# Cross-attention of a small transformer block: keys projected from the raw context, scores over 64 contracted rows, the factor 1/16 in the queries, probability copies on ScalarE

## The chip, the cores and the metric

The kernel runs on one core of one Trainium2 chip. The metric is the device time of one execution in microseconds. Of the kernel before there are three timed runs (415.55, 417.0 and 420.4 us, median 417.0) and one profiled execution, on which all rows below rest. Engines are named as in the profile: PE is TensorE (PEld its weight loads), DVE VectorE, ACT ScalarE, POOL GpSimd, SP SyncE, which here only issues DMA transfers.

## What is computed

Sixteen sequences of 64 queries with 256 features attend, in 8 heads of 32, to a context of 256 rows each. Then follow a causal self-attention and a feed-forward layer with 8 experts. The change touches only the first of the three:

```python
Qn = _layernorm(Q, pre_g, pre_b)          # Q is the layer norm of x
Kn = _layernorm(K, pre_g, pre_b)          # K and V are the context
q = (Qn @ Wq).reshape(B, Lq, H, HD)
k = (Kn @ Wk).reshape(B, Lk, H, HD)
v = (V @ Wv).reshape(B, Lk, H, HD)
scores = jnp.einsum('bqhd,bkhd->bhqk', q, k) / TEMP      # TEMP = 16
scores = jnp.clip(scores, -10000.0, 10000.0)
A = jax.nn.softmax(scores, axis=-1)
O = jnp.einsum('bhqk,bkhd->bqhd', A, v).reshape(B, Lq, D)
O = _layernorm(O, ln_g, ln_b)
O = O + jax.nn.gelu(O @ Wo, approximate=False)
```

The result is added to x.

## The kernel before

**Tiling.** Two sequences form a pair: 128 query rows, 512 context rows. There are 8 pairs (`PAIRS`, `NT`), and each pass of `xattn_step(n, ...)` finishes the attention of pair n while it prepares keys, values and queries of pair n + 1 and, with `ahead`, the context statistics of pair n + 2. `schedule` writes out steps 0, 1, 6 and 7 and loops over 2 to 5. `proj` is false in step 7, `post` is false in step 0, and `ahead` is false in steps 6 and 7. Behind the stage come eight steps of the self-attention, a search for the expert limits, and eight experts. Those stages use other functions and are not touched.

**Order.** There is no planner. Each engine has its own program, written out by hand, and executes it strictly in order; engines wait for each other by semaphores (`wait_ge`, `at_least`). What stands behind a waiting instruction on the same engine waits with it.

**Per step on TensorE** (L464): scores in four groups of two heads (`scores`, L413), where the queries lie in a block form `bdq` with 128 contracted rows of which 32 are not zero, and where the two sequences of the pair use the two halves of the array's columns; transposes of the normalised context (`z_transpose`, L367) and of the normalised queries; values of the next pair from the raw transposed context in three fp32r products of high and low halves (`keys_values`, L355, which despite its name makes values only); four groups of probability transposes (`prob_transpose`); two key projections in full fp32 from the normalised context `zT` (`key_project`, L381); query and output projection; and the product with the values.

**Per step on the others.** VectorE clips scores and takes their maxima (`row_max`), copies one half of the transposed context with its affine factors (`evac_z`), two of the four probability groups (`evac_probT`), and the queries into `bdq` in four pieces (`evac_q`), takes the context statistics (`ctx_stats`), and normalises (`query`, `z_out`). ScalarE has the exponentials, the other half of the context, the other two probability groups, the copies of keys and values, and the rounding of the raw context to its high half (`ctx_high`). GpSimd has, in this order in each step: the power -1/2 for the output's deviation (`rstd_out`), the output's affine factors (`norm_out`), then `z_ctx(n + 2)`, which waits for the context statistics, takes the power and normalises the context in four instructions, and last `ctx_low(n + 2)`, the low half of the transposed context, for which `keys_values(n + 2)` waits on TensorE (`cl_set`). SyncE's queue loads the context pair by pair (`load_pair`, L272), in both layouts.

**Start.** TensorE keeps its clock with 18 matmuls on zeros, then makes values, transposes, keys and queries of pair 0, and the first scores follow.

## Time and profile before

| | before |
|---|---|
| timed runs, us | 415.55, 417.0, 420.4 |
| profiled execution, us | 417.4 |
| its span, us | 415.5 |
| mean granted TensorE clock | 0.925 |
| busy share PE / DVE / ACT / POOL | 84% / 71% / 51% / 51% |

The span runs from the first to the last instruction. The granted clock is the share of full speed that TensorE was given: 1.00 is 2.4 GHz and 0.50 is 1.2 GHz. The busy time of a matmul includes its way through the pipeline, so consecutive matmuls overlap in the record and the distance between their starts is what each adds. A full fp32 matmul shows as two records, an fp32r matmul or a transpose as one. The cross-attention fills the first 172 us.

### The profile page before, as it was taken

Reading aid. Unit: us, or ns where it says so; the run is one execution under the profiler, and the core shown is the slowest. Engines: PE = TensorE matmul, PEld = TensorE weight load, DVE = VectorE, ACT = ScalarE, POOL = GpSimd, SP = SyncE. Lnnn points to the kernel's source line nnn. Section 1 sums busy time; section 2 is a strip of 40 time slices with the busy share of each in tenths; the row PEclk is TensorE's granted clock in tenths of the full one; section 3 lists DMA queues with packets and bytes.
Section 4 is the critical chain, followed back from the end, with each engine's and each line's share of the span. In section 5 each row is a group of like instructions: output and inputs, shape, how many; then the busy total and the mean of one; then the engine's idle time right before and its main releaser. Section 6 shows DMA issues by size and latency. Waiting matters only on the chain.

```text
span 415.5 us, 8791 instructions
## 1 busy us (share of the span) xinstructions
PE 350.2 (84%) x3015; PEld 273.4 (66%) x3015; DVE 296.9 (71%) x798; ACT 212.3 (51%) x418; POOL 209.8 (51%) x236
## 2 busy tenths in 40 slices
PE   5779699999999989889999994106898998989993
PEld 2646567767686756556666652103798997979992
DVE  3548988787877778888889874985686575674550
ACT  2136354544655834646454445400288784883760
POOL 3475835445254524334444421732639977777722
PEclk9799999999999999999999999555699998996998
DMA  8830113031600000480000001020408676765222
GB/s 253 278 91 13 52 50 103 2 103 52 181 0 0 0 2 2 151 280 28 28 25 25 25 27 50 3 101 13 139 18 250 172 213 176 194 199 137 39 25 25
DMA packets 28078, 36.62 MB, mean 88 GB/s; under 512 B 2448, under 2 KB 23440, under 8 KB 28048
## 3 DMA queue, kind: packets, MB, share of 16 engines
q1 hardware_dynamic: 24976, 32.03, 24.4%
q0 software_dynamic: 3072, 4.20, 5.6%
q8 instruction: 18, 0.29, 0.3%
q14 instruction: 12, 0.10, 0.1%
HBM read 32.03 MB, written 4.19 MB: 87 GB/s over the span
## 4 chain that ended last, share of the span: by engine, by line
PE 54%; DVE 16%; DMA 11%; ACT 7%; issue 6%; POOL 4%; POOLq 1%; SPq 0%; DVEq 0%; ACTq 0%
PE bank L419 6%; DMA ex<-h_dram,tok 6%; PE bank L387 5%; DMA out<-y,tok_out 4%; PE bank L545 3%; PE bank L528 3%; PE bank L444 3%; PE bank L362 3%; PE bank L717 3%; DVE over L1012 2%; PE bank L718 2%; PE bank L719 2%; PE bank L430 2%; PE bank L363 2%; PE bank L364 2%
## 5 line engine op out<-in xcount | busy, mean ns | idle before, releaser
L1339 ACT ACTIVATE hid_h<-bank,b 128x256 fp32r<-128x256 f32 x64 | 32.5, 508 | 36.1 <-PE bank L704 36.0
L1551 POOL TENSOR_TENSOR w_l<-shared,w_h 128x512 fp32r<-128x512 f32 x32 | 43.3, 1699 | 0.0
L1082 DVE TENSOR_TENSOR hid_l<-bank,hid_h 128x512 fp32r<-128x512 f32 x32 | 22.1, 691 | 27.6 <-ACT bank L1340 27.6
L1533 POOL DMA_INDIRECT ex<-h_dram,tok x16 | 23.5, 1470 | 34.1 <-issue 16.5
L717 PE MATMUL bank<-w_h,hid_h 128*128 128x256 f32 x128 | 38.7, 302 | 0.4 <-DVE hid_l L1082 0.3
L1144 ACT ACTIVATE arena<-arena,nmx 128x256 f32<-128x256 f32 x64 | 29.1, 503 | 19.1 <-DVE nmx L794 18.8
L1482 POOL TENSOR_TENSOR arena<-skT,head_rows 128x512 f32<-128x512 f32 x16 | 20.3, 1291 | 34.9 <-ACT sqT L1237 34.9
L718 PE MATMUL bank<-w_l,hid_h 128*128 128x256 f32 x128 | 37.8, 295 | 0.0
L719 PE MATMUL bank<-w_h,hid_l 128*128 128x256 f32 x128 | 37.7, 294 | 0.0
L702 PE MATMUL bank<-exT_h,w_h 128*128 128x256 f32 x128 | 37.2, 290 | 0.2 <-DVE exT_l L1075 0.2
L703 PE MATMUL bank<-exT_l,w_h 128*128 128x256 f32 x128 | 37.0, 289 | 0.0
L704 PE MATMUL bank<-exT_h,w_l 128*128 128x256 f32 x128 | 37.0, 289 | 0.0
L1544 POOL DMA_INDIRECT out<-y,tok_out x16 | 25.4, 1585 | 19.9 <-ACT y L1324 17.5
L419 PE MATMUL bank<-shared,bdq 128*64 128x256 f32 x256 | 32.8, 388 | 2.8 <-DVE bdq L783 2.0
L387 PE MATMUL bank<-shared,wk 128*128 128x512 f32 x64 | 31.8, 622 | 1.2 <-DVE shared L777 1.2
L1340 ACT ACTIVATE bank<-bank,b 128x256 f32<-128x256 f32 x64 | 30.9, 482 | 0.0
L791 DVE TENSOR_SCALAR arena<-bank 128x512 f32<-128x512 f32 x32 | 22.0, 687 | 8.7 <-PE bank L419 8.4
L717 PEld LDWEIGHTS bank<-w_h,hid_h 128*128 128x128 f32 x128 | 26.0, 203 | 0.8 <-DVE hid_l L1082 0.5
L718 PEld LDWEIGHTS bank<-w_l,hid_h 128*128 128x128 f32 x128 | 26.1, 204 | 0.0
L719 PEld LDWEIGHTS bank<-w_h,hid_l 128*128 128x128 f32 x128 | 26.1, 204 | 0.0
L702 PEld LDWEIGHTS bank<-exT_h,w_h 128*128 128x128 f32 x128 | 25.3, 198 | 1.1 <-DVE exT_l L1075 1.1
L362 PE MATMUL bank<-wv_h,ctxT_h 128*128 128x256 f32 x64 | 20.2, 316 | 6.3 <-DVE ctxT_l L826 3.9
(226 smaller groups left out, 988.0 us busy)
## 6 DMA issues: line engine op xcount, KB each, us to landing
shared<-in_w SPq DMA_DIRECT2D x16, 1024.0 KB, 7.4
shared<-in_ctx SPq DMA_DIRECT2D x8, 512.0 KB, 3.6
shared<-in_ctxT SPq DMA_DIRECT2D x8, 512.0 KB, 4.2
b<-in_b SPq DMA_DIRECT2D x8, 128.0 KB, 4.0
out<-x SPq DMA_DIRECT2D x8, 128.0 KB, 1.7
h_dram<-hh SPq DMA_DIRECT2D x8, 128.0 KB, 1.7
arena<-in_x SPq DMA_DIRECT2D x1, 768.0 KB, 8.5
sw<-in_sw SPq DMA_DIRECT2D x1, 768.0 KB, 5.6
```

What stands on the lines that cost most here:

```text
L362: mm(to, ctxT_h[:, c, keys], wv_h[:, c, :], start=(c == 0), stop=False)
L387: last = mm(R[g][:, :], wk[:, c, g * P:(g + 1) * P], zT[:, c, :], start=(c == 0), stop=(c == DK - 1))
L419: last = mm(S[p % 2][64 * b:64 * b + 64, j * SK:(j + 1) * SK], bdq[:, h // 4, h % 4, 64 * b:64 * b + 64], kT[:, h // 4, b * SK:(b + 1) * S ...
L702: mm(to, w1_h[u][:, c, cols], exT_h[:, c, :], start=(c == 0), stop=False)
L703: mm(to, w1_h[u][:, c, cols], exT_l[:, c, :], start=False, stop=False)
L704: last = mm(to, w1_l[u][:, c, cols], exT_h[:, c, :], start=False, stop=(c == DK - 1))
L717: mm(to, hid_h[:, f, cols], w2_h[u][:, f, :], start=(f == 0), stop=False)
L718: mm(to, hid_h[:, f, cols], w2_l[u][:, f, :], start=False, stop=False)
L719: last = mm(to, hid_l[:, f, cols], w2_h[u][:, f, :], start=False, stop=(f == FC - 1))
L1339: a.activation(hid_h[:, f, :], features, ACT.Gelu, bias=bias)
L1340: last = a.activation(features, features, ACT.Gelu, bias=bias)
L1551: last = g.tensor_tensor(w1_l[u][:, :, cols], w1[u][:, :, cols], w1_h[u][:, :, cols].bitcast(FP32), ALU.subtract)
```

## The change

Five things change together.

1. **Keys from raw context.** The layer norm of the context is moved behind the projection. Once at the start, `key_weights` scales the key weights by `pre_g`, subtracts their mean over the features (a matmul with a matrix of 1/256), splits the result into a high and a low fp32r half, and makes a bias per key feature from `pre_b`. Per pair, `key_project` then multiplies the raw transposed context by these halves in three fp32r products; `scale_k` on VectorE multiplies by the reciprocal deviation of each context row, and ScalarE adds the bias (`evac_k`). The transposes of the normalised context, their copies, and the normalisation on GpSimd go away.
2. **Reciprocal deviations by way of DRAM.** They are 512 numbers that are needed along the free axis in every partition. GpSimd's `key_rstd` takes the power, SyncE's queue writes them to DRAM and reads them back to all partitions (`spread_rstd`). `scale_k` waits for that read.
3. **Scores over 64 rows.** `bdq` holds two heads in two blocks of 64 columns, so that a matmul contracts 64 rows and gives 128 output rows; the two halves of the rows write to different banks. Eight matmuls in two groups replace sixteen in four.
4. **1/16 in the queries.** `evac_q` scales by a column that is 1/16 or 0 by head, in two instructions, and `row_max` negates in the reduction.
5. **Who does what, and when.** All four probability copies are ScalarE's. GpSimd normalises the output (`zo`). On VectorE `ctx_stats(n + 2)` stands behind `evac_q(n + 1)` and `query(n + 2)`. On ScalarE `ctx_high(n + 2)` waits for the key projections, which now read the same tile, and stands ahead of `evac_wo`. On TensorE both halves of the values come before the second group of scores.

```diff
+            def spread_rstd(m, u):
+                sp.wait_ge(rstd_set, m + 1)
+                alone(sp)
+                sp.dma_start(rstd_dram[bass.ds(m, 1), :].rearrange("a (p k) -> p (a k)", p=P), c_rstd[u][:, :]).then_inc(rstd_sent, 16)
+                at_least(sp, k_set, 2 * m - 2)
+                sp.wait_ge(rstd_sent, 16 * m + 16)
+                alone(sp)
+                sp.dma_start(rstd_rows[u], rstd_dram[bass.ds(m, 1), :].to_broadcast([P, 2 * SK])).then_inc(rstd_in[u], 16)
...
             with sp.Fori(0, 3) as i:
                 load_pair(2 * i + 2, 0)
+                spread_rstd(2 * i + 1, 1)
                 load_pair(2 * i + 3, 1)
+                spread_rstd(2 * i + 2, 0)
+            spread_rstd(PAIRS - 1, 1)
...
+            def key_weights():
+                pe.wait_ge(mean_set, 1)
+                pe.wait_ge(wkg_set, 1)
                 for c in range(DK):
-                    for k in range(4):
-                        last = tr(R[c][:, k * P:(k + 1) * P], zN[u][:, k, c * P:(c + 1) * P], ident[:, :])
-                    last.then_inc(zT_mm, 1)
+                    last = mm(S[0][:, 0:D], mean_w[:, :], wkg[:, c, :], start=(c == 0), stop=(c == DK - 1))
+                last.then_inc(wkm_mm, 1)
+                for g in range(2):
+                    for c in range(DK):
+                        last = mm(S[1][:, g:g + 1], wk[:, c, g * P:(g + 1) * P], preb[:, c:c + 1], start=(c == 0), stop=(c == DK - 1))
+                last.then_inc(wkm_mm, 1)
...
                 pe.wait_ge(v_set, 2 * m + g + 1)
+                cols = slice(g * P, (g + 1) * P)
                 for c in range(DK):
-                    last = mm(R[g][:, :], wk[:, c, g * P:(g + 1) * P], zT[:, c, :], start=(c == 0), stop=(c == DK - 1))
+                    mm(R[g][:, :], wk_h[:, c, cols], ctxT_h[:, c, :], start=(c == 0), stop=False)
+                    mm(R[g][:, :], wk_h[:, c, cols], ctxT_l[:, c, :], start=False, stop=False)
+                    last = mm(R[g][:, :], wk_l[:, c, cols], ctxT_h[:, c, :], start=False, stop=(c == DK - 1))
                 last.then_inc(k_mm, 1)
...
-            def scores(n, p):
-                at_least(pe, max_step, 12 * n + 3 * p - 5)
-                for j in range(2):
-                    h = 2 * p + j
-                    for b in range(2):
-                        last = mm(S[p % 2][64 * b:64 * b + 64, j * SK:(j + 1) * SK],
-                                  bdq[:, h // 4, h % 4, 64 * b:64 * b + 64], kT[:, h // 4, b * SK:(b + 1) * SK],
+            def scores(n, g):
+                at_least(pe, max_step, 8 * n + 4 * g - 1)
+                for b in range(2):
+                    for r in range(2):
+                        rows = slice(64 * r, 64 * r + 64)
+                        last = mm(S[r][:, b * SK:(b + 1) * SK], bdq[rows, g, b, :], kT[rows, g, b * SK:(b + 1) * SK],
                                   start=True, stop=True)
-                last.then_inc(s_mm, 1)
+                        if b == 1:
+                            last.then_inc(s_mm, 1)
...
                 scores(n, 0)
-                scores(n, 1)
                 if proj:
                     at_least(pe, wo_set, n - 1, 1)
-                    z_transpose(n + 1, w)
                     zq_transpose(n + 1)
-                    pe.wait_ge(zTa_set, n + 2)
                     keys_values(n + 1, 0)
+                    keys_values(n + 1, 1)
                 else:
                     pe.wait_ge(sw_in, SW_ALL)
                     pe.wait_ge(aconst_set, ACONST)
                     pe.wait_ge(wo_set, n)
                     z1_transpose(0)
-                scores(n, 2)
-                if proj:
-                    pe.wait_ge(zTv_set, n + 2)
-                    keys_values(n + 1, 1)
-                else:
                     qk_project(0)
-                scores(n, 3)
+                scores(n, 1)
...
+            def scale_k(m, u, turn, g):
+                dve.wait_ge(k_mm, 2 * m + g + 1)
+                if g == 0:
+                    dve.wait_ge(rstd_in[u], 16 * turn)
+                v.tensor_tensor(kT[:, g, :], R[g][:, :], rstd_rows[u], ALU.mult).then_inc(kr_set, 1)
+            def key_weights():
+                for c in range(DK):
+                    last = v.tensor_scalar(wkg[:, c, :], wk[:, c, :], preg[:, c:c + 1], None, ALU.mult)
+                last.then_inc(wkg_set, 1)
+                dve.wait_ge(wkg_set, 1)
+                dve.wait_ge(wkm_mm, 1)
+                v.tensor_tensor(wkc[:, :, :], wkg[:, :, :],
+                                S[0][:, 0:D].rearrange("p (a n) -> p a n", a=1).to_broadcast([P, DK, D]),
+                                ALU.subtract).then_inc(wkc_set, 1)
+                dve.wait_ge(wkm_mm, 2)
+                v.tensor_copy(kb[:, :], S[1][:, 0:2]).then_inc(kb_set, 1)
+                dve.wait_ge(wkh_set, 1)
+                v.tensor_tensor(wk_l[:, :, :], wkc[:, :, :], wk_h[:, :, :].bitcast(FP32), ALU.subtract).then_inc(wkl_set, 1)
             def evac_q(m):
                 dve.wait_ge(q_mm, m + 1)
-                for j in range(4):
-                    last = v.tensor_copy(bdq[32 * j:32 * j + 32, :, j, :],
-                                         X[32 * j:32 * j + 32, 0:D].rearrange("p (g n) -> p g n", g=2))
+                for j in range(2):
+                    last = v.tensor_scalar(bdq[:, :, :, 64 * j:64 * j + 64],
+                                           X[:, 0:D].rearrange("p (g b n) -> p g b n", g=2, b=2),
+                                           head_scale[:, j:j + 1], None, ALU.mult)
                 last.then_inc(q_set, 1)
...
             def xattn_step(n, u, load, proj, post, ahead, second):
                 row_max(n, 0)
-                if proj:
-                    evac_z(n + 1)
                 row_max(n, 1)
-                if post:
-                    z_out(n - 1)
                 row_max(n, 2)
                 row_max(n, 3)
-                evac_probT(n, 0)
+                if proj:
+                    scale_k(n + 1, 1 - u, load, 0)
+                    scale_k(n + 1, 1 - u, load, 1)
                 if not post:
                     dve.wait_ge(x_in, 16)
                     query_stats(2, PAIRS, 3)
-                if ahead:
-                    ctx_stats(n + 2, u, load + 1 - u)
-                elif proj:
+                if proj and not ahead:
                     residual(0)
                     z_attn(0)
                     residual(1)
                 if post:
                     evac_onT(n - 1)
-                evac_probT(n, 2)
                 if proj:
                     evac_q(n + 1)
                     if not post:
                         dve.wait_ge(x_rr_set, 2)
                     if ahead:
                         query(n + 2)
+                        ctx_stats(n + 2, u, load + 1 - u)
...
             def evac_k(m, g):
-                act.wait_ge(k_mm, 2 * m + g + 1)
-                a.copy(kT[:, g, :], R[g][:, :]).then_inc(k_set, 1)
-            def evac_z(m):
-                act.wait_ge(zT_mm, 2 * m + 1)
-                a.activation(zT[:, 0, :], R[0][:, :], ACT.Identity, bias=preb[:, 0:1], scale=preg[:, 0:1]).then_inc(zTa_set, 1)
+                act.wait_ge(kr_set, 2 * m + g + 1)
+                a.activation(kT[:, g, :], kT[:, g, :], ACT.Identity, bias=kb[:, g:g + 1]).then_inc(k_set, 1)
...
+                at_least(act, k_mm, 2 * m)
...
                 exps(n, 1)
                 if not proj:
                     evac_sq(0)
+                if proj:
+                    evac_v(n + 1, 1 - u, 1)
+                evac_probT(n, 0)
                 exps(n, 2)
-                if proj:
-                    evac_v(n + 1, 1 - u, 1)
+                evac_probT(n, 1)
                 exps(n, 3)
                 if proj:
                     evac_k(n + 1, 0)
-                evac_probT(n, 1)
+                evac_probT(n, 2)
+                evac_probT(n, 3)
                 if proj:
                     evac_k(n + 1, 1)
-                evac_probT(n, 3)
+                if ahead:
+                    ctx_high(n + 2, u, load + 1 - u)
                 if post:
                     evac_wo(n - 1, R[0] if proj else X)
-                if ahead:
-                    ctx_high(n + 2, u, load + 1 - u)
...
-            def z_ctx(m, u):
+            def key_rstd(m, u):
                 pool.wait_ge(cstat_set, m + 1)
-                link(g.tensor_tensor(c_rstd[:, :], c_veps[:, :], minus_half[:, 0:4], ALU.pow), p_step, m + 1)
-                at_least(pool, zT_mm, 2 * m - 2)
-                alone(pool)
-                for k in range(4):
-                    last = g.tensor_scalar(zN[u][:, k, :], ctxN[u][:, k, :], c_negmean[:, k:k + 1], c_rstd[:, k:k + 1],
-                                           ALU.add, ALU.mult)
-                last.then_inc(z_set, 1)
+                at_least(pool, rstd_sent, 16 * m - 16)
+                g.tensor_tensor(c_rstd[u][:, :], c_veps[:, :], minus_half[:, 0:4], ALU.pow).then_inc(rstd_set, 1)
...
-                g.tensor_tensor(o_rstd[:, :], o_veps[:, :], minus_half[:, 0:1], ALU.pow).then_inc(ro_set, 1)
+                link(g.tensor_tensor(o_rstd[:, :], o_veps[:, :], minus_half[:, 0:1], ALU.pow), ro_set, n + 1)
+                alone(pool)
+                link(g.tensor_scalar(zo[:, :], o_n[:, :], o_negmean[:, :], o_rstd[:, :], ALU.add, ALU.mult), zo_set, n + 1)
...
                 if ahead:
-                    z_ctx(n + 2, u)
+                    key_rstd(n + 2, u)
                     ctx_low(n + 2, u)
```

## Rows read from the trace of the kernel before

**Rows 1.** The chain of waits, one steady step: start us, length us, what

```profile
65.52 1.75 PE bank L419 x16
...
68.73 0.39 PE bank L362
...
70.42 1.01 PE bank L419 x8
...
74.06 0.59 PE bank L430 x4
74.65 1.72 PE bank L387 x4
...
83.36 1.75 PE bank L419 x16
```

**Rows 2.** The same chain, start and landmarks of the stage

```profile
18.81 3.60 PE bank L387 x4
...
27.26 1.95 PE bank L419 x16
...
50.92 0.36 PE bank L362
...
140.26 0.39 PE bank L362
```

**Rows 3.** Timeline of VectorE: start us, length us, engine, line, operation, tiles, wait

```profile
12.17 0.16 DVE L819 TENSOR_SCALAR x_v<-x_mv 128x2 f32<-128x2 f32 x1
...
60.94 0.42 DVE L803 COPY onT<-bank 128x256 f32<-128x256 f32 x1 [0.35 <-PE bank L404]
...
62.71 1.72 DVE L783 COPY bdq<-bank 32x256 f32<-32x256 f32 x4 [0.64 <-PE bank L397]
64.46 0.41 DVE L772 TENSOR_SCALAR zq<-arena,x_negmean,x_rr 128x256 f32<-128x256 f32 x1
...
76.24 1.39 DVE L761 BATCH_NORM_STATS2 c_stats<-shared 128x6 f32<-128x256 f32 x4
...
78.27 0.16 DVE L767 TENSOR_SCALAR c_veps<-c_mv 128x4 f32<-128x4 f32 x1
...
172.31 0.14 DVE L881 TENSOR_SCALAR o_veps<-o_mv 128x1 f32<-128x1 f32 x1
```

**Rows 4.** Timeline of TensorE

```profile
61.61 1.06 PE L397 MATMUL bank<-zqT,wq 128*128 128x128 f32 x8
...
71.58 0.28 PE L363 MATMUL bank<-wv_l,ctxT_h 128*128 128x256 f32 x1
...
72.77 0.28 PE L364 MATMUL bank<-wv_h,ctxT_l 128*128 128x256 f32 x1
```

**Rows 5.** Costliest groups: busy us, mean ns of one, idle before and its releaser

```profile
L791 DVE TENSOR_SCALAR arena<-bank 128x512 f32<-128x512 f32 x32 | 22.0, 687 | 8.7 <-PE bank L419 8.4
```

**Rows 6.** DMA issues: size of each, median us from issue to landing

```profile
shared<-in_ctx SPq DMA_DIRECT2D x8, 512.0 KB, 3.6
...
h_dram<-hh SPq DMA_DIRECT2D x8, 128.0 KB, 1.7
```

**Rows 7.** Timeline of GpSimd

```profile
60.67 1.03 POOL L1365 TENSOR_TENSOR c_rstd<-c_veps,minus_half 128x4 f32<-128x4 f32 x1 [4.88 <-DVE c_veps L767]
...
64.97 2.37 POOL L1375 TENSOR_TENSOR ctxT_l<-shared,ctxT_h 128x1024 fp32r<-128x1024 f32 x1 [0.88 <-ACT ctxT_h L1180]
```

**Rows 8.** Timeline of TensorE, instructions after long waits (wait in brackets)

```profile
11.26 0.36 PE L362 MATMUL bank<-wv_h,ctxT_h 128*128 128x256 f32 x1 [3.92 <-DVE ctxT_l L826]
...
254.95 0.44 PE L575 MATMUL bank<-ident,hh 128*128 128x128 f32 x2 [2.19 <-DVE hh L954]
...
344.43 0.44 PE L690 MATMUL bank<-ident,ex 128*128 128x128 f32 x2 [2.38 <-DMA ex<-h_dram,tok]
...
374.77 0.69 PE L690 MATMUL bank<-ident,ex 128*128 128x128 f32 x2 [2.75 <-DMA ex<-h_dram,tok]
```

**Rows 9.** Stretches: length, busy of each engine, then granted clock (0.50), DMA, GB/s

```profile
346.70:350.00 3.30, 3.30 (x18) 3.30 (x17) 2.63 (x5) 0.49 (x1) 2.44 (x2) 0.50 0.44 128
374.00:380.50 6.50, 5.73 (x37) 5.50 (x38) 4.55 (x12) 3.17 (x2) 5.03 (x4) 0.50 0.67 177
```

More of the change, by code:

```diff
@@ L1185, in xattn_first @@
                 ctx_high(0, 0, 1)
+                act.wait_ge(wkc_set, 1)
+                a.copy(wk_h[:, :, :], wkc[:, :, :]).then_inc(wkh_set, 1)
                 evac_v(0, 0, 0)
                 evac_v(0, 0, 1)
[L1188 to L1189 removed]
+                evac_zq(0)
+                act.wait_ge(kb_set, 1)
                 evac_k(0, 0)
```

113 lines of the change are left out of this document (53 added, 60 removed).

## The prediction

> **What bounds the kernel now.** I read the chain of waits first. Between 65.52 and 83.36 us it is one steady step of the cross-attention, 17.84 us long, and nearly every piece of it is TensorE's [rows 1]: the first scores (1.75 for 16 records), the rest of the scores in groups of eight at 1.01, transposes of four at 0.59 where the step enters them, key projections at 1.72 for four records. The one piece of another engine stands ahead of 68.73, where the value projections wait for ScalarE's copy of the transposed context. So TensorE is full in this stage, and work taken from it should shorten the step, unless another loop through the engines is nearly as long. That is the question here. The landmarks of the stage come from the same chain and VectorE's timeline: first scores at 27.26, value projections of pair 2 at 50.92 and of pair 7 at 140.26 [rows 2], the last statistics of an output ready at 172.31 [rows 3]. From 50.92 to 140.26 there are five intervals of 17.87.
>
> Then I read the timelines of the other engines for the durations of what is moved, and TensorE's long waits together with the granted clock.
>
> **What TensorE loses.** Scores: 32 records become 16, in two groups of eight. Such a group takes 1.01 [rows 1], so 2.0 instead of 3.8 us. The eight transposes of the context go (about 0.9), and with them the wait for ScalarE. The key projection of one group is four records of 512 columns in 1.72 now and becomes six fp32r matmuls of 512 columns. No row has that shape; the 256-column ones follow each other at 0.119 (71.58 to 72.77 is ten of them [rows 4]). Twice that for each is 1.43 as the upper end; the same columns without the share that does not grow with columns give about 1.30. I take 1.35. TensorE's sum per step is then 17.8 less 1.8, 0.9, 0.8 and the 0.7 of waits, about 13.6.
>
> The pairing of scores is the first unknown. Before, two matmuls share the array by columns, and 8 records take 1.01; unpaired they would take four times 0.43 (the key projection's 512 columns per record, halved twice), 1.7 to 1.85. After, they share it by rows. I take 1.01, the nearest row, which has the same array split in two, and keep 1.85 as the other end. The Trainium skill, TensorEngine Tiling (Array Packing), Key Properties, says that different tiles run their loads and matmuls in parallel, and under its gotchas that row tiles must go to different banks, as these do; by it a group stays near 1.0, by the other end it would be 1.85, and no row here shows a row tile.
>
> **What the other engines get.** VectorE: four clips of 0.69 with maxima as long (1.4 each [rows 5]), two scalings of keys from PSUM (0.65 each), the copy of onT 0.42, two scaled query copies instead of four (1.72 for four, so about 0.8), the query normalisation 0.41, the context statistics from 76.24 to 78.43, less the small negation, 2.1 [rows 3], and the output statistics, about 1.6 as now: 12.6 us. ScalarE gets two more probability copies, loses one context copy, and has about 10.6. GpSimd loses four normalisations and gains one of 256 columns: about 7. None of these fills 17 us. The third instruction of each maximum, which applied -1/16, goes as well and stood beside TensorE's work: zero. The two transfers of the reciprocal deviations (a write that lands in about 1.7, a read, which I bound by the 3.6 of a load twice as large, two issues [rows 6]) take about 6 us after their power, and their reader comes about 8.4 us after it: hidden in the steady steps, with 2.4 us to spare.
>
> **The loop that is new.** The statistics of pair n+2 move behind the query copy on VectorE. On GpSimd the power waits for these statistics, and the low half of the transposed context (2.37 us) is queued behind the power, although its own input is ready earlier: ScalarE's rounding, which now waits for the key projections, ends some 4 us after them, the power some 6.5 after. The value projections of the next step wait for that low half. Before, the statistics came right after the probability copies, the normalisations on GpSimd filled the time, and the low half ended at 67.34, before TensorE asked. After, starting from the value projections of pair n+1: 24 matmuls 2.85; scores 1.01; transposes 0.59; keys 1.35; transposes 0.44; keys 1.35; their end 0.2; the scaling before the copy of onT 0.65; onT 0.42; to TensorE 0.15; query projection with its end 1.1 (61.61 [rows 4] until VectorE starts at 62.71 [rows 3]); query copies 0.8; query normalisation 0.36; statistics 2.1; to GpSimd 0.1; power 1.03 and low half 2.37 [rows 7]; to TensorE 0.15. Sum 17.0 us, against 17.87: only 0.85 per step is gained of the 4 us that TensorE saves. The rest becomes an idle stretch: after the value projections start, TensorE is done with the next first scores and the query transposes at 14.0, and so waits 3.0 us in every step.
>
> **The terms, clock unchanged.** (a) Start: TensorE begins with the mean of the weights once VectorE has scaled them, after the query statistics that end at 12.33 [rows 3], so near 13.2; its work to the end of the first query projection is about 7.9 us at full clock and up to 11.3 with twice 1.7 us lost (below), then the query copies and issue, 1.2. First scores between 22.3 and 25.7, and the reciprocals, whose write queues behind the loads still landing, can hold them to 27. I take 24.3 for 27.26: minus 3.0. (b) In the first two steps the low half of pair 2 now also waits for query normalisation and statistics after the chain on GpSimd, in place of the four normalisations: 25.1 instead of 23.66 from the first scores, plus 1.4. (c) Five intervals: 5 x -0.85, minus 4.2. (d) From the last value projections to 172.31: two probability copies leave VectorE in each step, but the residuals still stand ahead of onT there: minus 0.6, between -2 and +1.5. Together minus 6.4. The profiled execution took 417.4 with a span of 415.5 (1.9 around it), so 411.0; the median shown is 417.0, 0.4 below it. The later stages are the same code and count as zero.
>
> **(e) The clock.** That idle stretch has a price that the sum so far leaves out. TensorE's waits of 3.92 (before 11.26), 2.38 (before 344.43) and 2.75 (before 374.77) [rows 8] were each followed or overlapped by a stretch at the lower level, 1.2 instead of 2.4 GHz: the granted clock is 0.50 in the stretches of [rows 9], 3.3 us long after the second wait and 6.5 after the third. One of 2.19 (before 254.95) was followed by no fall until another wait. So a fall takes 1.7 us of TensorE's progress, or 3.3 where it is the long one; four key records took 3.60 at the lower level at 18.81 [rows 2] against 1.72, 1.9 lost. After the change the wait of 3.0 us lies right before the 7.9 us of the loop in which TensorE is the one waited for, so the loss is on the path. There are six such waits (pair 2, there even near 8 us, to pair 7), and the two at the end of the stage weigh less. Bounds: none falls, 0; all six twice, 20. Nearest rows: each over 2.3 us fell. Where the wait lies differs between steps, so I let two of six escape or cost nothing: four times 1.7, plus 6.8. Total 417.4 - 6.4 + 6.8 = 417.8, written 418.
>
> **The rivals.**
> Forecast, 0.42: the step becomes GpSimd's and VectorE's loop, and the clock gives back what is won. 414 to 422.
> Clock holds, 0.23: for it speaks that the wait of 2.19 brought no fall by itself; against it the three long waits of [rows 8]. Result 411, between 407 and 414.
> Slower, 0.23: the same idle stretch before the value projections is followed by a fall in every step, and in one or two of them it is the long one of [rows 9]. It decides from about seven times 1.7: 7 x 1.7 = 11.9, so 417.4 - 6.4 + 11.9 = 423, and nine give 426.
> Scores not paired, 0.08: +0.84 in the loop and as much beside it; five intervals and the ends cost about 7, and the wait stays, so with the falls 424, without any 418.
> The engines that empty PSUM set the step, 0.04: this needs the low half on time. VectorE's 12.6 plus its wait for the query projection gives about 13.7 per step, five times 4.2 less, near 393. The Trainium skill, TensorEngine Tiling (Array Packing), PSUM Bottleneck, warns that after a faster TensorE the copies out of PSUM may become the limit; by its rule the time would be this one, and the order of GpSimd's queue speaks against it.
>
> **The numbers.** Predicted 418. The range leaves out the PSUM case, the lower part of the clock-holds case and the worst falls: 409 to 425. A measurement here tells about 1% from no change, that is 413 to 421. Faster: 0.17 of clock holds, 0.04, and 0.07 of the forecast's lower end, 0.28. Slower: 0.20, 0.06 and 0.08, 0.34. Same 0.38.
>
> **What would show it.** After: in the chain of a steady step, statistics on VectorE, power and low half on GpSimd right before the value projections, with TensorE idle about 3 us there; a step near 17.0 where the clock is 1.00 and near 18.7 where it fell; eight score records in about 1.0; a group of keys in about 1.35; the scaling of keys not released by a DMA. The prediction is wrong if the low half is ready before TensorE asks, if the granted clock stays at 1.00 throughout the stage, or if a score group takes 1.7 or more.

## The result

The changed kernel takes 418.5 us (median of 12 runs, 415.72 to 426.65), the kernel before 416.19 (12 runs, 410.82 to 420.49). The ratio is 1.0088 with a 95% interval of 1.0051 to 1.0126: 0.9% slower, a small loss that the interval sets apart from no change. It lies inside the range of 409 to 425 and 0.5 us from the forecast of 418. Runs of one kernel differ mainly in how often the lower clock was granted, and the ratios leave out runs far above the fastest of the same kernel. The profiled execution of the changed kernel took 420.58 us (span 418.9), that of the kernel before 417.4 (span 415.5).

The busy time of the engines, from the page of the changed kernel:

```profile
PE 332.7 (79%) x2867; PEld 277.0 (66%) x2867; DVE 270.8 (65%) x732; ACT 218.2 (52%) x427; POOL 194.2 (46%) x216
```

TensorE went from 84% to 79% and the span did not shrink: what TensorE no longer does has become waiting. The chain of waits of the changed kernel over one steady step (start us, length us, what), the counterpart of [rows 1]:

```profile
66.11 2.35 POOL ctxT_l L1399
68.50 0.39 PE bank L387
...
71.64 1.06 PE bank L450 x8
72.70 0.59 PE bank L461 x4
73.29 0.24 PE bank L415
...
77.73 1.14 PE bank L427 x8
78.90 0.14 DVE bdq L823
...
79.69 0.41 DVE zq L795
80.09 1.33 DVE c_stats L785 x4
...
81.98 0.18 DVE c_veps L790
82.39 0.95 issue
83.33 2.36 POOL ctxT_l L1399
85.74 0.38 PE bank L387
```

Where [rows 1] is TensorE nearly throughout, this chain leaves TensorE at 78.87 and comes back at 85.74: query copies, query normalisation and context statistics on VectorE, then GpSimd's queue. The 0.95 of "issue" before the low half is the power in front of it; GpSimd's timeline (the wait in brackets) shows that the low half has no wait of its own, it only stands behind the power, which waited 10 us for the statistics:

```profile
82.34 1.03 POOL L1395 TENSOR_TENSOR c_rstd<-c_veps,minus_half 128x4 f32<-128x4 f32 x1 [10.00 <-DVE c_veps L790]
83.33 2.35 POOL L1399 TENSOR_TENSOR ctxT_l<-shared,ctxT_h 128x1024 fp32r<-128x1024 f32 x1
```

TensorE's waits in the first 170 us, grouped (total us, times, longest):

```profile
PE bank L387 <- POOL ctxT_l L1399: 18.8, 7, 4.8
PE bank L397 <- DVE shared L806: 5.3, 1, 5.3
PE bank L427 <- DVE onT L838: 4.7, 1, 4.7
```

Seven waits for the low half, 2.46 to 2.59 in the steady steps and 4.8 before pair 2, and one of 4.7 for the copy of onT, near the end of the stage. The clock stands in the stretches (length, busy time of PE, PEld, DVE, ACT, POOL, granted clock, DMA share, GB/s). Two steady steps and one late stretch:

```profile
68.50:85.74 17.24, 14.54 (x149) 12.15 (x149) 11.45 (x31) 10.42 (x22) 6.63 (x8) 1.00 0.31 77
85.74:104.43 18.69, 16.06 (x148) 13.49 (x149) 10.95 (x29) 9.74 (x20) 6.60 (x8) 0.91 0.29 72
...
152.00:159.00 7.00, 4.91 (x36) 4.11 (x36) 2.48 (x9) 0.37 (x1) 1.25 (x2) 0.51 0.00 0
```

The same work takes 17.24 at a clock of 1.00 and 18.69 where the clock fell to 1.2 GHz for a while.

**The balance of the two profiled executions.** First scores: 25.59 for 27.26, minus 1.67. From there to the value projections of pair 2: 24.40 for 23.66, plus 0.74. The five steady intervals: 90.33 for 89.34, plus 0.99. From the value projections of pair 7 to the last statistics of an output: 34.50 for 32.05, plus 2.45. All that follows: 245.8 for 245.1, plus 0.7. The sum is 3.2 us, the difference of 420.58 and 417.4.

The table has the landmarks of every kernel's profiled execution: start of the value projections of pair 2, length of the five intervals to pair 7, from there to the last output statistics ("tail"), and what is left of the execution ("rest"). "Lost" sums, over stretches of 1 us within the stage, the part of the clock not granted. The last two columns are medians of all runs.

| kernel | pair 2 | five | tail | rest | lost | median | before beside it |
|---|---|---|---|---|---|---|---|
| before | 50.92 | 89.34 | 32.05 | 245.1 | 3.4 | 416.19 | |
| after | 49.99 | 90.33 | 34.50 | 245.8 | 15.3 | 418.50 | 416.19 |
| e1_warm | 52.66 | 86.10 | 39.35 | 242.1 | 15.4 | 419.45 | 418.67 |
| e2_low_first | 47.82 | 76.04 | 36.05 | 245.3 | 11.9 | 404.37 | 418.67 |
| e3_stats_slot | 49.50 | 76.11 | 33.78 | 245.4 | 13.6 | 402.95 | 418.67 |
| e4_before_late | 51.68 | 118.14 | 33.76 | 250.1 | 22.2 | 452.28 | 418.67 |
| e5_tail | 53.21 | 92.78 | 29.01 | 245.1 | 18.8 | 417.97 | 417.86 |
| e6_warm_tail | 50.24 | 86.02 | 29.02 | 239.5 | 6.8 | 405.01 | 417.86 |
| e7_slot_tail | 50.17 | 76.13 | 28.99 | 247.0 | 12.0 | 402.42 | 417.86 |
| e8_best | 43.29 | 73.97 | 28.99 | 245.3 | 5.1 | 390.73 | 417.86 |
| e9_warm_only | 53.64 | 86.01 | 34.48 | 242.4 | 13.6 | 412.87 | 416.69 |
| e10_row_order | 43.19 | 73.96 | 30.47 | 240.7 | 6.8 | 393.00 | 416.69 |
| e11_warm_start | 44.73 | 73.94 | 29.00 | 247.0 | 5.1 | 393.91 | 416.69 |

Two cautions for reading the table. Behind the stage all kernels execute the same work (e8_best, e10_row_order and e11_warm_start only make some of its constants at another time), and yet the rest lies between 239.5 and 250.1 us; so of a difference of two totals several us can come from there, and the three columns of the stage say more about an edit. And each row has one profiled execution, which can lie some us from the median (e9_warm_only: 416.52 for 412.87), while the medians of the kernel before, taken anew beside each group of kernels, differ by up to 2.5 us.

### The profile page after: what moved, and what is told of

It reads as the page before. It is cut to its first block, busy times and chain, and to the rows that moved or that the text cites. A ratio compares the mean times of both kernels' runs of the same rounds, so it can differ in the third digit from the quotient of the medians.

```text
span 418.9 us, 8447 instructions
## 1 busy us (share of the span) xinstructions
PE 332.7 (79%) x2867; PEld 277.0 (66%) x2867; DVE 270.8 (65%) x732; ACT 218.2 (52%) x427; POOL 194.2 (46%) x216
## 4 chain that ended last, share of the span: by engine, by line
PE 47%; DVE 17%; DMA 11%; issue 10%; ACT 7%; POOL 7%; POOLq 1%; DVEq 0%; SPq 0%; ACTq 0%
DMA ex<-h_dram,tok 6%; POOL ctxT_l L1399 4%; DMA out<-y,tok_out 4%; PE bank L568 3%; PE bank L551 3%; PE bank L740 3%; PE bank L461 3%; PE bank L741 3%; PE bank L742 3%; DVE over L1040 2%; PE bank L387 2%; PE bank L450 2%; PE bank L388 2%; PE bank L389 2%; DVE c_stats L785 2%
## 5 line engine op out<-in xcount | busy, mean ns | idle before, releaser
L740 PE MATMUL bank<-w_h,hid_h 128*128 128x256 f32 x128 | 39.7, 310 | 0.4 <-DVE hid_l L1110 0.3
L1395 POOL TENSOR_TENSOR c_rstd<-c_veps,minus_half 128x4 f32<-128x4 f32 x8 | 8.2, 1029 | 67.2 <-DVE c_veps L790 67.2
L1560 POOL DMA_INDIRECT ex<-h_dram,tok x16 | 22.7, 1417 | 35.9 <-issue 25.7
L741 PE MATMUL bank<-w_l,hid_h 128*128 128x256 f32 x128 | 38.7, 302 | 0.0
L387 PE MATMUL bank<-wv_h,ctxT_h 128*128 128x256 f32 x64 | 21.5, 336 | 18.8 <-POOL ctxT_l L1399 18.8
L387 PEld LDWEIGHTS bank<-wv_h,ctxT_h 128*128 128x128 f32 x64 | 14.7, 230 | 20.7 <-POOL ctxT_l L1399 20.7
L740 PEld LDWEIGHTS bank<-w_h,hid_h 128*128 128x128 f32 x128 | 27.1, 211 | 0.7 <-DVE hid_l L1110 0.5
L741 PEld LDWEIGHTS bank<-w_l,hid_h 128*128 128x128 f32 x128 | 27.2, 212 | 0.0
L742 PEld LDWEIGHTS bank<-w_h,hid_l 128*128 128x128 f32 x128 | 27.1, 212 | 0.0
```

The source lines that it names most:

```text
L387: mm(to, ctxT_h[:, c, keys], wv_h[:, c, :], start=(c == 0), stop=False)
L740: mm(to, hid_h[:, f, cols], w2_h[u][:, f, :], start=(f == 0), stop=False)
L741: mm(to, hid_h[:, f, cols], w2_l[u][:, f, :], start=False, stop=False)
L742: last = mm(to, hid_l[:, f, cols], w2_h[u][:, f, :], start=False, stop=(f == FC - 1))
```

## The experiments

**Is the loop through GpSimd's queue the bound? The low half ahead of the power.**

```diff
-                    key_rstd(n + 2, u)
                     ctx_low(n + 2, u)
+                    key_rstd(n + 2, u)
```

> The changed kernel with one exchange on GpSimd: in each step the low half of the transposed context stands ahead of the power for the key deviations. Theory (the low half is late only because it is queued behind a power that waits for late statistics): the wait before the value projections goes, then the scaling of the keys waits for the read from DRAM (power 1.0, write 1.6, read 5.4 after it), the interval becomes 14.9 us, the clock stays up, and the time falls by 12 to 20 us, near 403. Rival A (the engines that empty PSUM set the step): interval near 16 to 17, time down by less than 6. Rival B (ScalarE's rounding is what comes late): GpSimd waits for it, interval stays 17, time unchanged.

Measured: 404.37 us, ratio 0.9624 [0.9568, 0.9681]. The steady intervals are 14.4 to 15.1 where the clock is 1.00. GpSimd's timeline shows the low half waiting for ScalarE's rounding, as it should, and the waits of other engines between 60 and 130 us show what is late next:

```profile
61.84 2.37 POOL L1399 TENSOR_TENSOR ctxT_l<-shared,ctxT_h 128x1024 fp32r<-128x1024 f32 x1 [6.92 <-ACT ctxT_h L1205]
64.31 1.03 POOL L1395 TENSOR_TENSOR c_rstd<-c_veps,minus_half 128x4 f32<-128x4 f32 x1
```

```profile
DVE shared L802 <- DMA shared<-rstd_dram: 2.7, 4, 0.9
```

Two lines swapped on one engine give 14 us by medians. So the loop that the prediction named is the one that sets the step in the changed kernel. What comes last now is the trip of the reciprocals through DRAM: VectorE waits for it 0.9 us at most, but the chain of waits of this kernel goes round through power, write, read, scaling of the keys, query projection and statistics in every steady step.

**The same loop opened at its other end: the statistics in VectorE's idle place.**

```diff
                 row_max(n, 1)
+                if ahead:
+                    ctx_stats(n + 2, u, load + 1 - u)
                 row_max(n, 2)
...
                         query(n + 2)
-                        ctx_stats(n + 2, u, load + 1 - u)
```

> The changed kernel with the context statistics moved on VectorE from behind the query normalisation to between the second and the third maximum, where VectorE waits 3.4 us for scores in the changed kernel; GpSimd's order is as in the changed kernel. Theory: the power is done long before the low half's input, the wait before the value projections goes, and the read from DRAM is early too; interval 14.9 us, set by VectorE, time down by 14 to 20 us, near 402. Rival A (the engines that empty PSUM set the step at 16 to 17): time down by less than 6. If this and the exchange on GpSimd give the same, the order alone is the cause; if this one is faster by 1 us per step, the DRAM round trip is the next limit there.

Measured: 402.95 us, ratio 0.9587 [0.9532, 0.9642]. One of its steps among the stretches:

```profile
95.79:110.85 15.06, 14.48 (x150) 12.09 (x150) 11.31 (x29) 9.61 (x20) 6.69 (x7) 1.00 0.15 52
```

TensorE is busy for 14.5 of 15.1 us, VectorE for 11.3 and ScalarE for 9.6. With the low half on time the step is close to TensorE's own work again, at 14.9. What holds the last few tenths is looked at with e8_best below.

**What does the new place of the statistics cost by itself?** The kernel before, with this one move of the change:

```diff
-                if ahead:
-                    ctx_stats(n + 2, u, load + 1 - u)
-                elif proj:
+                if proj and not ahead:
                     residual(0)
...
                         query(n + 2)
+                        ctx_stats(n + 2, u, load + 1 - u)
```

> The kernel before with one part of the change alone: on VectorE the context statistics stand behind the query copies and the query normalisation, as in the changed kernel. Theory (late statistics delay power, normalisations and low half on GpSimd): value projections wait in every step, the interval grows from 17.9 to 21.8 us, time up by 20 to 26 us, near 440, more where the clock falls. Rival (this order costs nothing by itself, and the loss of the changed kernel comes from the DRAM round trip or from the new key path): time within 3 us of the kernel before.

Measured: 452.28 us, ratio 1.0765 [1.0706, 1.0824]; the expected 20 to 26 was too little. TensorE's timeline shows a part of the reason: each step waits over 3 us for the normalised context, and the clock falls in every one of these waits, before it ends. Instructions after waits, and a stretch behind the second:

```profile
72.48 1.97 PE L372 MATMUL bank<-ident,shared 128*128 128x128 f32 x8 [3.28 <-POOL shared L1367]
96.15 1.97 PE L372 MATMUL bank<-ident,shared 128*128 128x128 f32 x8 [3.45 <-POOL shared L1367]
119.80 1.97 PE L372 MATMUL bank<-ident,shared 128*128 128x128 f32 x8 [3.16 <-POOL shared L1367]
```

```profile
96.00:103.00 7.00, 6.84 (x32) 5.60 (x33) 2.87 (x7) 3.77 (x8) 4.73 (x6) 0.57 0.43 150
```

A step takes 23.6, 5.8 more than before. Its low-clock stretches are twice as long as those in the changed kernel (3.4 us lost in each step here, 1.7 there). The expected interval was 21.8, so 9 us of the excess are in the five intervals; another 5.0 us against the kernel before lie behind the stage, where the code is the same, and that part is not the move's own. By medians this one move costs the old kernel 34 us; in the changed kernel it costs the 15.5 us that e3 won back. There the step grew from 14.9 to 17.2 or 18.7, here from 17.8 to 23.6. In the old kernel four normalisations and the transposes of the context also stand behind the power, and its clock falls more; how the difference divides between the two was not measured.

**Does the clock take back what the step gains?** The first try put matmuls on zeros, whose output is not used, before the value projections (4 in step 0, 24 in step 1, 10 in each later step):

```diff
                     zq_transpose(n + 1)
+                    keep_clock({0: 4, 1: 24}.get(n, 10) if isinstance(n, int) else 10)
                     keys_values(n + 1, 0)
```

> The changed kernel with matmuls on zeros put on TensorE between the query transposes and the value projections of each step (4 in step 0, 24 in step 1, 10 in the others, 2.2 us at full clock, less than the wait of 2.5 there). Nothing else is changed. Theory (the wait lets the clock fall, and each fall costs about 1.5 us on the path): the granted clock stays at 1.00 from the second step on, every steady interval between value projections is 17.2 us instead of 17.2 or 18.7, and the time is 3 to 6 us below the changed kernel, near 413 to 415. Rival (the falls lie where TensorE is not waited for, or come whatever it does): intervals stay mixed, time within 1 us of the changed kernel.

Measured: 419.45 us, ratio 1.0066 [1.0009, 1.0123]. All five intervals are 17.2, 4.2 us less than in the changed kernel, as expected. The total missed: the 24 matmuls of step 1 ran at the lower clock and came out 2.7 us late at pair 2, and the clock fell from 151 to 168 in the tail, which took 39.35 instead of 34.50. The next kernel drops the fillers of step 0, has ten in step 1 as in the others, and leaves the rest alone:

```diff
                     zq_transpose(n + 1)
+                    keep_clock(0 if isinstance(n, int) and n == 0 else 10)
                     keys_values(n + 1, 0)
```

> The changed kernel with ten extra matmuls on zeros (output not used) between the query transposes and the value projections of every step from step 1 on, and nothing else: VectorE's tail stays as the change made it. It separates the two things that e6_warm_tail did together. Theory, the clock falls of the steady steps are what took the gain: five intervals of 17.2 (86.0 beside 90.33), value projections of pair 7 near 136.3, TensorE's wait for onT of about 4.6 us still there, tail 31 to 34.5, total 407 to 411, and runs closer together than those of the changed kernel (415.7 to 426.7). Rival, the order of the tail was the larger part: total 413 or more, so that e6_warm_tail's 405 is mostly its other move.

Measured: 412.87 us, ratio 0.9944 [0.9897, 0.9991]. A step of it:

```profile
88.00:105.21 17.21, 16.68 (x157) 13.11 (x158) 10.94 (x29) 9.75 (x20) 6.62 (x8) 1.00 0.27 78
```

Beside 17.24 and 18.69 above: the loop is as long as it was, TensorE is merely not idle in it, and the clock stays at 1.00. All five intervals come out at 17.1 to 17.2, together 4.3 us less than in the changed kernel: that is the price of the falls in the steady steps. Against the changed kernel the total is 5.6 us lower by medians, 1.4% by the ratios, but the 5.6 is not this price alone: in the profiled executions (416.52 for 420.58) pair 2 came 3.65 later and the untouched rest took 3.4 less. The total is 1.9 us above the top of what was expected. In the profiled execution the clock fell twice before pair 2, which came at 53.64, at 28 to 36 and 49 to 53; e5_tail below, without fillers, has falls from 28 and from 48 us too and pair 2 at 53.21, so they come without the fillers as well. The rival began at 413, hardly above the measured value, so how much the tail holds needs its own run.

**The tail: onT ahead of the residuals in step 6.**

```diff
+                if post:
+                    evac_onT(n - 1)
                 if proj and not ahead:
                     residual(0)
                     z_attn(0)
                     residual(1)
-                if post:
-                    evac_onT(n - 1)
```

> The changed kernel with one move on VectorE: in the last step with projections but no statistics ahead, the copy of onT stands before the residuals instead of behind them. In the changed kernel TensorE waits 4.65 us for that copy (154.09) and from 152.6 to 159 its clock is at the lower level. Theory, that the order of the residuals and the fall after the wait make the tail longer than forecast: the wait becomes about 0.5 to 1, no fall there, kv of pair 7 to the stage's last statistics 34.5 becomes 30 to 32, total 3 to 4.5 us less (about 414 to 415 beside 418.5). Rival, the tail is bound by the residuals themselves, which must be done anyway before the first statistics of the self-attention: they come later, the stage's end moves by less than 1 and the total stays within 1 us. Steady intervals as in the changed kernel (17.2, or 18.7 where the clock falls).

Measured: 417.97 us, ratio 0.9892 [0.9838, 0.9946]. In the changed kernel the instruction in question is this one, on TensorE's timeline:

```profile
154.09 2.05 PE L427 MATMUL bank<-zqT,wq 128*128 128x128 f32 x8 [4.65 <-DVE onT L838]
```

The wait is gone and the tail takes 29.01, 5.5 us less. The runs of this kernel fall in two groups, five between 411.6 and 416.4 (clock 0.89 to 0.91) and five between 419.6 and 420.4 (0.89), and the profiled one (420.11) is of the second: four of its five intervals are 18.6 to 19.6 long. The median lies in the gap between the groups and the ratio is that of the first, so neither alone describes this kernel; the expected 414 to 415 is missed by both groups. The tail is repaired, and the falls before pair 2 (53.21 for 49.99) and in the steady steps can give it back. Both mended together:

> The kernel of e5_tail with ten extra small matmuls on zeros (their output is not used) between the query transposes and the value projections of every step from step 1 on; none in step 0, where e1_warm with more of them arrived 2.7 us late at the value projections of pair 2. Theory, the clock is what is given back: the five steady intervals are 17.2 each (86.0 in all against 90.33), pair 2's value projections within 0.5 us of 49.99, no fall in the steady steps, and with the tail mended a total of 409 to 412, the sum without falls of the prediction (411). Rival A, the clock falls elsewhere instead, as it did in the tail of e1_warm: intervals 17.2 but the total no lower than 414. Rival B, the fillers are too few and steps still fall: intervals 18.7 in two or more of five, total as e5_tail.

Measured: 405.01 us, ratio 0.9738 [0.9658, 0.9818]; runs from 404.35 to 408.26, of the changed kernel from 415.72 to 426.65. TensorE's waits in the first 170 us:

```profile
PE bank L397 <- DVE shared L807: 5.5, 1, 5.5
PE bank L387 <- POOL ctxT_l L1400: 3.8, 7, 1.4
```

18.8 us of waits for the low half became 3.8, and the wait for onT is no longer listed. The five intervals (86.02) and pair 2 (50.24) came as expected, the tail took 29.02 as in e5. The total is 4 us under the lowest that was expected, and that lies behind the stage, where the rest took 239.5 instead of 245.8 and less of the clock was lost (23.9 us for 30.2). Why the later stages were spared in this kernel is open.

**Loop and tail together, and the best version.** e7_slot_tail is e3_stats_slot with the move of e5_tail.

> The kernel of e3_stats_slot (context statistics between the second and third maximum on VectorE) with the copy of onT ahead of the residuals in the last step with projections. If the two are independent, its time is that of e3_stats_slot less what e5_tail gives: TensorE's 4.7 us wait for onT there goes, 3 to 4.5 us less, total 398.5 to 400. Rival, the tail is bound by something else once the step is shorter: within 1 us of e3_stats_slot (403).

Measured: 402.42 us, ratio 0.965 [0.9581, 0.9719]. The tail shrank from 33.78 to 28.99 as expected; the total only by 0.5. In the profiled executions pair 7 came 0.7 later and the rest took 1.6 more. The ratios of the two kernels, against different runs of before, overlap. So the expectation for the total missed, and where the 4 us went is only partly seen. e8_best adds the first step:

```diff
                 row_max(n, 1)
+                if not post:
+                    dve.wait_ge(x_in, 16)
+                    query_stats(2, PAIRS, 3)
+                elif ahead:
+                    ctx_stats(n + 2, u, load + 1 - u)
...
                     scale_k(n + 1, 1 - u, load, 1)
                 if not post:
-                    dve.wait_ge(x_in, 16)
-                    query_stats(2, PAIRS, 3)
+                    ctx_stats(n + 2, u, load + 1 - u)
```

In it GpSimd also makes the constants of the later stages behind the low half of pair 2.

> The kernel of e7_slot_tail with step 0 mended too: the query statistics take the idle place of VectorE between the second and third maximum, the context statistics of pair 2 follow the scaling of keys, and the constants that GpSimd makes for the later stages stand behind the low half of pair 2 instead of ahead of the loop. In e3_stats_slot the first interval (pair 1 to pair 2) is 21.5 us, of which pair 2's statistics, power and low half at the end of step 0 are the chain. Theory: this interval falls to 15 to 17.5, total 393 to 396. Rival, the load of the query rows or of pair 2 ends this wait: the interval stays over 20 and the total within 1 us of e7_slot_tail.

Measured: 390.73 us, ratio 0.9341 [0.9257, 0.9425]. The interval from pair 1 to pair 2 fell from 21.5 to 14.27, more than expected, and so did the total. Not all of it need be the new order: e7_slot_tail had the lower clock from 28 to 35 and from 48 to 55 us, e8_best at neither place (5.1 us lost in the stage for 12.0), and the three moves were made together. A steady step:

```profile
72.54:87.44 14.90, 14.57 (x150) 12.12 (x150) 11.21 (x29) 9.71 (x20) 6.69 (x7) 1.00 0.33 90
```

TensorE is busy for 14.57 of 14.90 us, nearly full as in the kernel before, but in 14.9 us instead of 17.8. This version beats both. The chain of waits shows what the last 0.3 us are:

```profile
73.11 0.61 DVE arena L832
...
75.68 1.40 DVE c_stats L785 x4
...
78.46 0.70 DVE nmx L834
...
80.56 0.86 ACT arena L1175 x2
...
81.46 0.66 PE bank L461 x4
82.14 1.13 PE bank L427 x8
83.26 0.87 PE bank L440 x4
84.13 2.01 PE bank L473 x64
...
86.41 0.43 DVE o_n L908
```

Unlike [rows 1], it passes through TensorE for 4.7 us only (81.46 to 86.14). Before that stand clips, maxima and context statistics on VectorE and exponentials and probability copies on ScalarE. So by this chain a loop through the engines that empty PSUM sets the 14.9, with TensorE's own work about 0.3 us shorter: both are limits at once, and taking work from TensorE alone would give little more. The chain of e3_stats_slot has the same form.

**Pairing of row tiles**, on e8_best, where TensorE has hardly any slack:

```diff
-                for b in range(2):
-                    for r in range(2):
+                for r in range(2):
+                    for b in range(2):
```

> The kernel of e8_best, where TensorE is busy for 14.5 of the 14.86 us of a step, with the four matmuls of a score group in another order: both sequences on the upper 64 rows, then both on the lower 64, instead of upper and lower in turn. The work is the same. Theory, the two row halves work at the same time only when neighbours in the queue use different halves: then one pair of neighbours is left of two, a group takes 1.5 to 1.7 instead of 1.06, and five steps with two groups each cost 0.9 to 1.2 us per step, total 5 to 9 us more. Rival, pairing is not what makes the group short, or the array finds the pair by itself: group stays 1.06 and the total within 1 us.

Measured: 393.0 us (388.27 to 396.42), not to be told from e8_best. A group of scores and what follows it on TensorE's timeline; first in this kernel, then in e8_best:

```profile
40.64 1.14 PE L450 MATMUL bank<-shared,bdq 64*128 64x256 f32 x8
41.71 0.44 PE L407 MATMUL bank<-ident,zq 128*128 128x128 f32 x2
```

```profile
56.42 1.13 PE L450 MATMUL bank<-shared,bdq 64*128 64x256 f32 x8
57.49 0.44 PE L407 MATMUL bank<-ident,zq 128*128 128x128 f32 x2
```

It is 1.07 from the start of the group to the next instruction in both.

The theory of neighbours fell. Eight records of 256 columns would take 1.72 one after the other (four of 512 did, [rows 1]). Record by record the trace of either kernel has the eight in four pairs: the two of a pair start 7 ns apart in e8_best and 13 to 14 ns in this kernel, the next pair 0.22 to 0.32 us later, and the last pair holds in both the last record of either half, the two that raise the semaphore for VectorE. So the two row halves do work at the same time, and in this kernel the partners are not neighbours in the queue.

**The start**, on e8_best, with more matmuls on zeros ahead of the key weights:

```diff
-                keep_clock(18)
+                keep_clock(32)
```

> The kernel of e8_best with 32 instead of 18 matmuls on zeros at the very start (their output is not used). In the changed kernel TensorE waits 5.3 us for the scaled key weights after these and has the lower clock from 12.6 to 19.2 us; first scores came at 25.59 (26.14 in e8_best), against 24.3 in the prediction. Theory, the fall is what made the start longer than forecast: the wait becomes under 1 us, the granted clock stays at 1.00 from 12 to 20, first scores 1.7 to 3 us earlier (23.1 to 24.4) unless the reciprocals' transfer holds them, total 2 to 3 us less than e8_best's 390.7. Rival, the chain of VectorE and ScalarE or the transfers set the start, or the fall comes a few us later instead: first scores within 0.7 us of 26.14 and the total as e8_best.

Measured: 393.91 us (388.03 to 396.3, four runs), ratio 0.9363 [0.9245, 0.9481]; no gain over e8_best, so the expected 2 to 3 us are missed. TensorE's wait for the scaled weights became 1.69, not under 1; the clock no longer falls at 12 us and the first query projection starts at 20.41 instead of 23.95. But the first scores come at 24.47 instead of 26.14, only 1.67 earlier. VectorE's and SyncE's timelines say why:

```profile
22.25 1.29 DVE L802 TENSOR_TENSOR shared<-bank,shared 128x512 f32<-128x512 f32 x2 [3.58 <-DMA shared<-rstd_dram]
```

```profile
8.68 1.22 SPq L302 DMA_DIRECT2D rstd_dram<-c_rstd  x1
18.11 0.35 SPq L306 DMA_DIRECT2D shared<-rstd_dram  x1
```

The write of 2 KB is issued at 8.68 and the read that waits for it only at 18.11. Most such writes of this run landed in 1.4 us, this one took 9.4; the load of 768 KB issued at 8.07 took 9.8 and so landed at nearly the same time. The write comes through only with the loads issued ahead of it, as the prediction feared. The changed kernel issues the same read at 18.10. TensorE now waits 3.01 for the keys, and the clock is at the lower level from 23.7 to 33.9 us; pair 2 comes 1.4 later than in e8_best. The fall only moved.

## Why the prediction was right, point by point

**The loop** was right, and e2 and e3 show it from two sides. Its terms: value projections to scores 3.07 (2.85 in the sum), scores 1.06 (1.01), keys 1.40 (1.35; their fp32r matmuls follow each other at 0.235 where [rows 4] gave 0.119 for half the columns), statistics 2.1 (2.1), power and low half 1.03 and 2.35 (1.03 and 2.37). The whole is 17.2 for 17.0. TensorE's own work in a step was under-sized: 14.5 busy for the 13.6 of the sum, so it waited 2.46 to 2.59 in place of 3.0, and with the loop open a step takes 14.9. VectorE's terms as the text lists them add up to 12.2, not 12.6; it was busy for 11.2 to 11.5. The rival of the engines that empty PSUM was not what the changed kernel shows, as the low half is late in it. It asked for 13.7 us per step; with the low half on time (e3, e8_best) the step is 14.9, set by a loop through VectorE, ScalarE and TensorE together. By the Trainium skill, TensorEngine Tiling (Array Packing), PSUM Bottleneck, the copies may become the limit after a faster TensorE; the trace of e8_best agrees in part: its chain of waits passes through these engines, though VectorE is busy for only 11.2 of 14.9 us and TensorE for 14.6.

**Scores paired**: yes, in either order. By the Trainium skill, TensorEngine Tiling (Array Packing), Key Properties, different tiles can load and multiply in parallel; the trace agrees, with 1.06 for a group and its records starting in pairs.

**(a) The start, a step that missed**: minus 1.67 for minus 3.0. The query projection was late through 3.4 us lost by a clock fall from 12 to 19 us, which begins near the end of the wait of 5.3 for the scaled key weights. But the forecast 24.3 is about what e11 reached without that fall (24.47), held there by the reciprocals' transfer. The text gave 22.3 to 25.7, and up to 27 with the transfer; the value taken was one that the start reaches only without the fall.

**(b)** plus 0.74 for plus 1.4, with a fall in it. **(c)** minus 4.2 without falls was foreseen; the intervals without falls give 5 x (17.2 - 17.87), minus 3.3.

**(d) The tail, the second step that missed, and by more than its range**: plus 2.45 for minus 0.6, with plus 1.5 as the upper end. The text itself says that the residuals stand ahead of onT in that step; it did not price the wait. TensorE, now done earlier, waits 4.65 for that copy, and the clock falls in the wait, at 152.2, and stays low until 159. e5 gives the price, 5.5 us of stage: the term of -0.6 was mis-sized because this wait was put at nothing.

**(e) The clock**: the mechanism was right. The size per fall in a steady step is 1.45 (18.69 less 17.24), not 1.7. In the profiled execution three of five intervals are longer by 1.3 to 1.45, the first of them through the end of the fall at pair 2, and there is another fall in the tail. With the waits of the steady steps filled (e9, e6, e1) the five intervals take 4.2 to 4.3 us less; the sum had 6.8.

So the forecast's 418 holds partly by luck, through errors that cancel. It meant plus 1.0 on the 417.0 known then; plus 2.3 on 416.19 was measured. Against the sum of 417.8 the profiled execution's 420.58 is 2.8 more: start 1.3 and tail 3.05 worse than their terms, steady steps without falls 0.9 worse, later stages 0.7 worse; (b) 0.7 better, and the falls in the steady steps 4.2 (90.33 less 86.1) for the 6.8 of the sum. Of the other rivals, the clock did not hold. The slower case needed seven falls on the path; the run of 426.65 us, granted clock 0.875, looks like it, but it was not traced.

## What to carry to other kernels

When work is taken from a full engine, walk the loop through the other engines' queues with the new order before crediting the gain: here two instructions in the wrong order on GpSimd held 14 us, and the statistics placed late on VectorE held 15.5. Price each new wait of TensorE twice, for itself and for the clock, and look for it in the last iterations too, where the order of work differs. Filling the waits of the steady steps also brought the runs closer together, from 10.9 us apart (twelve runs) to 5.2 (ten runs of e9); but the kernel before, without such waits in its steady steps, has its runs 9.7 apart too, so scatter alone does not point to them.

## What was not expected of the hardware

The waits before the value projections of four steady steps of the changed kernel, on TensorE's timeline:

```profile
68.50 0.39 PE L387 MATMUL bank<-wv_h,ctxT_h 128*128 128x256 f32 x1 [2.46 <-POOL ctxT_l L1399]
85.74 0.38 PE L387 MATMUL bank<-wv_h,ctxT_h 128*128 128x256 f32 x1 [2.59 <-POOL ctxT_l L1399]
104.43 0.58 PE L387 MATMUL bank<-wv_h,ctxT_h 128*128 128x256 f32 x1 [2.52 <-POOL ctxT_l L1399]
123.12 0.39 PE L387 MATMUL bank<-wv_h,ctxT_h 128*128 128x256 f32 x1 [2.57 <-POOL ctxT_l L1399]
```

Among these the length of the wait does not decide whether the clock falls: those of 2.52 and 2.59 were followed by a fall, those of 2.46 and 2.57 were not. The low-clock stretches recorded in the changed kernel's stage lost 1.7, 3.4 or 5.1 us each. And filling one wait does not remove falls for good: in e1 the fall of the tail lasted from 151 to 168 instead of 152 to 159, and in e11 one of the same length came at 23.7 instead of 10.4.
